# Transposing the inner rows of the experts by DMA instead of on TensorE

## Chip, cores and metric

One core of one Trainium2 chip. The metric is the time of one execution on the device in microseconds. TensorE is called PE (PEld its weight loads), VectorE DVE, ScalarE ACT, GpSimd POOL, SyncE SP; PEq, DVEq and SPq are their sequencers.

## The reference, cut to what matters

Two layers of a gated transformer over x of shape 2 x 1024 x 256, that is 2048 rows of 256 in 16 row tiles of 128. Each layer adds a cross-attention to 77 keys and then a mixture of experts. The change touches only the mixture:

```python
# layer 0: 15 routed experts, 3 chosen per row, and 1 shared expert of 1024 columns
# layer 1: 8 experts, 2 chosen per row, their two gates renormalised
h = gelu(einsum('btd,edf->ebtf', x, W1) + b1)     # 256 -> 512 per routed expert, exact GELU
out = einsum('ebtf,efd->ebtd', h, W2) + b2        # 512 -> 256
y = einsum('ebtd,bte->btd', out, gated)           # gated: the chosen gates, else 0
x = x + tanh(g_ffn[L]) * (y ...)                  # layer 0 also: + shared expert + its input
```

## The kernel before, in words

The whole program is unrolled. For each layer it runs `attention`, `route`, `experts` and `combine`, in blocks with a barrier between. `route` sorts the pairs of row and expert into tiles of 128 slots that all belong to one expert: 62 tiles in layer 0 and 39 in layer 1, whatever the data (`routed_tiles`). It leaves tables of the row of each slot, the place of each slot's result, and the expert of each tile (`self.eid`), and it starts the gathers of the first four tiles. In layer 0 the shared expert runs inside `route` (class `Dense`).

`experts` (L1018) works tile by tile. fp32 operands are split in two fp16 halves (high = rounded value, low = the rest); each product is three matmuls: high x high weight, high x low weight, low x high weight. For tile t:

- `gather` on POOL (L785): 128 rows of x from DRAM into `xin`, four buffers (XB = 4).
- `turn_x` on PE (L1091): two fp32 transposes into `ps_x`. ACT rounds them into `xh` (L1143, `columns_high`), DVE takes the rest into `xl` (L1175, `columns_low`).
- `hidden` on PE (L1100): 6 matmuls, 128 rows x 512 columns, into `ps_h`, one buffer.
- `bias_hidden` on DVE (L1185): adds the bias row of the tile's expert, into `h_pre`, one buffer. Its expert number is read from memory into a register ahead of it (L1179). In layer 1 the biases of all experts lie in SBUF; in layer 0 (`streamed`) SP loads the row, spread over 128 partitions, into one of three buffers `b1` (L1062), again after reading the expert number (L1059).
- `active` on ACT (L1149): GELU into `h`, two buffers.
- `turn_h` on PE (L1109): four fp32 transposes of `h` into `ps_t`, one buffer.
- `hidden_high` on ACT (L1155) and `hidden_low` on DVE (L1193): the halves `hh` and `hl`, out of `ps_t`.
- `rows_out` on PE (L1118): 12 matmuls into `ps_y`. `keep` on DVE (L1202) adds the output bias into `y`, and POOL stores the rows by an indirect DMA (L1074).

PE's order in one round is hidden(t+2), turn_h(t+1), rows_out(t), turn_x(t+4). DVE's is bias_hidden(t+2), hidden_low(t+1), keep(t), columns_low(t+4). ACT's is hidden_high(t+1), active(t+2), columns_high(t+4). These orders are written out by hand; each engine works its own in order and waits on semaphores. `Dense` uses the same pattern (its rounding of SBUF values on ACT is L1446, its GELU L1439) and is not changed. L403 is an elementwise DVE operation in the preparation of keys. The weights are picked by a register with the expert number (`e_of`, L1129 for PE).

## Time and profile before

| | us |
|---|---|
| median of 3 runs | 845.36 (844.22 to 849.46) |
| the profiled execution's own time | 847.52 |
| its span, first to last instruction | 845.8 |

The span is what the rows below are measured in. It was at a mean granted clock of 0.939 of TensorE's full speed. A row of the timeline gives the start, the duration, the engine, the line, the operation, what it writes and reads, and in brackets how long the engine had been idle and what released it.

### The profile page before, as it was taken

What the parts mean: (1) busy time and instruction counts of PE and PEld (TensorE: products, weight loads), DVE (VectorE), ACT (ScalarE), POOL (GpSimd) and SP (SyncE); (2) the same over time, 40 slices, a digit from 0 to 9 for tenths busy, and PEclk for the clock granted to TensorE, in tenths of its full rate; (3) what the DMA queues carried; (4) which work ended last, traced back from release to release, by engine and by line L of the source; (5) the groups of instructions that cost most, each with busy time, mean ns of one, the idle gap of its engine ahead of it and who ended that gap; (6) DMA issues with size and microseconds to landing.
All of it is one profiled execution on the core that took longest, in us unless ns stands there. A gap on an engine that the chain in (4) does not pass through costs nothing. (4 is left out here: it accounts for less than half of the span.)

```text
span 845.8 us, 17227 instructions
## 1 busy us (share of the span) xinstructions
PE 744.2 (88%) x5328; PEld 571.1 (68%) x5328; DVE 569.1 (67%) x1191; ACT 404.7 (48%) x833; POOL 388.6 (46%) x419
## 2 busy tenths in 40 slices
PE   4699999699997999999999679499998159999977
PEld 2578888556664777777777448388887137777756
DVE  2678888799862666666666354379998756666643
ACT  2166666466673444444444414176776114444434
POOL 2535563545545456565665200434453335665630
PEclk9999999989998999999999867799999569999998
DMA  5103222141435545554545362113323312222219
GB/s 167 53 27 94 94 89 94 57 151 56 129 116 162 149 161 166 158 167 155 165 158 166 108 207 75 50 35 114 103 95 100 156 38 70 83 81 83 83 57 299
DMA packets 53345, 96.59 MB, mean 114 GB/s; under 512 B 9383, under 2 KB 32299, under 8 KB 53133
## 3 DMA queue, kind: packets, MB, share of 16 engines
q1 hardware_dynamic: 43564, 69.00, 26.0%
q0 software_dynamic: 9696, 26.49, 9.2%
q8 instruction: 50, 0.82, 0.4%
q14 instruction: 35, 0.28, 0.1%
HBM read 75.88 MB, written 19.58 MB: 113 GB/s over the span
## 5 line engine op out<-in xcount | busy, mean ns | idle before, releaser
L1074 POOL DMA_INDIRECT expert_rows_out<-l_e_y,dest_of_slot x101 | 99.7, 987 | 123.2 <-DVE l_e_y L1202 123.2
L1118 PE MATMUL l_e_ps_y<-weights,l_e_hh 128*128 x808 | 137.8, 273 | 0.4 <-DVE l_e_hl L1193 0.4
L1155 ACT CAST l_e_hh<-l_e_ps_t 128x512 f16<-128x512 f32 x101 | 59.1, 585 | 137.1 <-PE l_e_ps_t L1109 137.1
L1100 PE MATMUL l_e_ps_h<-weights,l_e_xh 128*128 x404 | 122.0, 384 | 2.6 <-DVE l_e_h_pre L1185 2.0
L785 POOL DMA_INDIRECT l_xin<-rows_normalised,row_of_slot x101 | 99.0, 981 | 42.7 <-issue 36.4
L1118 PE MATMUL l_e_ps_y<-weights,l_e_hl 128*128 x404 | 110.1, 273 | 0.0
L1193 DVE TENSOR_TENSOR l_e_hl<-l_e_ps_t,l_e_hh 128x512 f16<-128x512 f32 x101 | 69.9, 692 | 32.5 <-ACT l_e_hh L1155 32.3
L1118 PEld LDWEIGHTS l_e_ps_y<-weights,l_e_hh 128*128 128x128 f16 x808 | 79.0, 98 | 9.0 <-issue 0.9
L620 PE MATMUL l_ps_ta<-l_vals,weights 128*128 128x102 f32 (+1 forms) x640 | 78.0, 277 | 0.0
L1100 PE MATMUL l_e_ps_h<-weights,l_e_xl 128*128 x202 | 77.6, 384 | 0.0
L620 PEld LDWEIGHTS l_ps_ta<-l_vals,weights 128*128 128x128 f32 (+1 forms) x640 | 74.1, 192 | 0.2
L523 POOL TENSOR_TENSOR rstd<-rstd,neg_half 128x1 f32<-128x1 f32 x32 | 21.3, 666 | 113.7 <-DVE rstd L685 106.2
L1149 ACT ACTIVATE l_e_h<-l_e_h_pre 128x512 f32<-128x512 f32 x101 | 63.9, 633 | 6.7 <-DVE l_e_h_pre L1185 6.7
L1143 ACT CAST l_e_xh<-l_e_ps_x 128x256 f16<-128x256 f32 x101 | 37.5, 372 | 59.4 <-PE l_e_ps_x L1091 59.4
L1469 POOL TENSOR_TENSOR d_hl<-d_h,d_hh 128x512 f16<-128x512 f32 x32 | 44.0, 1376 | 43.7 <-ACT d_hh L1446 43.6
L1185 DVE SCALAR_TENSOR_TENSOR l_e_h_pre<-l_e_ps_h,l_e_b 128x512 f32<-128x512 f32 x62 | 42.9, 692 | 31.4 <-PE l_e_ps_h L1100 31.4
L1109 PEld LDWEIGHTS l_e_ps_t<-ident,l_e_h 128*128 128x128 f32 x404 | 50.2, 141 | 20.1 <-ACT l_e_h L1149 0.9
L712 DVE TENSOR_REDUCE l_smax<-l_ps_s 128x16 f32<-128x1232 f32 x32 | 45.8, 1431 | 25.1 <-PE l_ps_s L547 25.1
L1109 PE MATMUL l_e_ps_t<-ident,l_e_h 128*128 128x128 f32 x404 | 60.7, 273 | 0.4 <-DVE l_e_hl L1193 0.4
L1100 PEld LDWEIGHTS l_e_ps_h<-weights,l_e_xh 128*128 128x128 f16 x404 | 39.7, 98 | 30.3 <-issue 5.5
L1175 DVE TENSOR_TENSOR l_e_xl<-l_e_ps_x,l_e_xh 128x256 f16<-128x256 f32 x101 | 42.9, 425 | 18.3 <-ACT l_e_xh L1143 11.5
L1291 PE MATMUL l_c_ps_mix<-weights,l_c_diag 128*128 128x256 f32 x160 | 41.6, 428 | 13.5 <-DMA weights<-expert_rows_out 13.5
(206 smaller groups left out, 1559.4 us busy)
## 6 DMA issues: line engine op xcount, KB each, us to landing
weights<-in_weights SPq DMA_DIRECT2D x32, 512.0 KB, 3.8
l_e_b<-in_biases SPq DMA_DIRECT2D x62, 256.0 KB, 3.3
d_stage<-in_weights SPq DMA_DIRECT2D x18, 512.0 KB, 4.2
weights<-expert_rows_out SPq DMA_DIRECT2D x16, 384.0 KB, 5.1
rows_normalised<-l_rows_n SPq DMA_DIRECT2D x32, 128.0 KB, 1.7
weights<-expert_rows_out SPq DMA_DIRECT2D x16, 256.0 KB, 5.9
weights<-in_biases SPq DMA_DIRECT2D x1, 3072.0 KB, 11.0
x_all<-in_x SPq DMA_DIRECT2D x4, 512.0 KB, 7.5
```

What stands on the lines that cost most here:

```text
L620: mm = nc.tensor.matmul(ps_av[:, w0:w0 + VW, :].rearrange("p h e -> p (h e)"), probs_t[0:chunk_rows(c), c, :], vals[0:chunk_rows(c), n // ...
L712: nc.vector.tensor_reduce(smax[:, a % 2], scores, AX_X, ALU.max).then_inc(smax_done, 1)
L785: self.nc.gpsimd.indirect_dma_start(self.xin[:, a % XB, :], None, self.xd, bass.IndirectOffsetOnAxis(ap=self.row_of_slot[:, a:a + 1], axis ...
L1074: nc.gpsimd.indirect_dma_start(self.yg, bass.IndirectOffsetOnAxis(ap=self.dest_of_slot[:, c:c + 1], axis=0), y[:, c % 2, :], None).then_in ...
L1100: mm = nc.tensor.matmul(ps_h[:], part[:, t % 2, c, :], weight(t, w, c * HID, HID), start=(c == 0 and part is xh and w == 0), stop=(c == DC ...
L1109: mm = nc.tensor.transpose(ps_t[:, c * P:(c + 1) * P], h[:, t % 2, c * P:(c + 1) * P], self.ident[:])
L1118: mm = nc.tensor.matmul(ps_y[:, t % 2, 0:D], part[:, t % 2, c, :], weight(t, w, DC * HID + c * D, D), start=(c == 0 and part is hh and w = ...
L1149: nc.scalar.activation(h[:, t % 2, :], h_pre[:], ACT.Gelu).then_inc(h_ready, 1)
L1155: nc.scalar.copy(hh[:, t % 2].rearrange("p c t -> p (c t)"), ps_t[:]).then_inc(hh_ready, 1)
L1175: nc.vector.tensor_tensor(xl[:, t % 2].rearrange("p c t -> p (c t)"), ps_x[:, t % 2, 0:D], xh[:, t % 2].rearrange("p c t -> p (c t)"), ALU ...
L1193: nc.vector.tensor_tensor(hl[:, t % 2].rearrange("p c t -> p (c t)"), ps_t[:], hh[:, t % 2].rearrange("p c t -> p (c t)"), ALU.subtract).t ...
L1469: self.nc.gpsimd.tensor_tensor(self.hl[:, i % self.HB, :], self.h[:, i % 2, :], self.hh[:, i % self.HB, :], ALU.subtract).then_inc(self.hl ...
```

## The change

The four transposes on PE and their PSUM buffer go. ACT rounds `h` as it lies, rows on partitions, into the first half of `h_parts`; DVE puts the rest into the second half; then one transposing DMA on SP's queue turns both halves (128 x 1024 fp16) into `h_t`, three buffers. `rows_out` reads them there. Each tile's GELU, rounding and low half now stand in one round; `rows_out` follows three tiles behind `hidden` (LEAD = 3) instead of two. `ps_h` has two buffers. SP no longer loads the bias rows: ACT does, each right behind a GELU, three ahead of the first columns. On POOL the store of tile a - 8 follows the gather of tile a. The diff, cut to its core:

```diff
--- before.py
+++ after.py
@@ -1021,6 +1021,7 @@
         n_exp = E + shared
         N = routed_tiles(L)
         streamed = shared > 0
+        LEAD, HT = 3, 3
         pre = f"l{L}_e_"
         sem = lambda name: self.sem(pre + name)
         with ExitStack() as tmp:
@@ -1029,17 +1030,18 @@
             xin = self.xin
             xh, xl = sb("xh", [P, 2, DC, P], F16), sb("xl", [P, 2, DC, P], F16)
             h = sb("h", [P, 2, HID], F32)
-            hh, hl = sb("hh", [P, 2, HC, P], F16), sb("hl", [P, 2, HC, P], F16)
+            h_parts, h_t = sb("h_parts", [P, 2, 2, HID], F16), sb("h_t", [P, HT, 2, HC, P], F16)
             y = sb("y", [P, 2, D], F32)
             h_pre = sb("h_pre", [P, HID], F32)
             BB = 3
             if streamed:
                 b1 = sb("b1", [P, BB, HID], F32)
                 b2 = self.out_bias_table(E)
-            ps_x, ps_h, ps_t, ps_y = psb("ps_x", [P, 2, 512]), psb("ps_h", [P, HID]), psb("ps_t", [P, HID]), psb("ps_y", [P, 2, 512])
+            ps_x, ps_h, ps_y = psb("ps_x", [P, 2, 512]), psb("ps_h", [P, 2, HID]), psb("ps_y", [P, 2, 512])
             x_turned, xh_ready, xl_ready = sem("x_turned"), sem("xh_ready"), sem("xl_ready")
             h_done, h_biased, h_ready = sem("h_done"), sem("h_biased"), sem("h_ready")
-            h_turned, hh_ready, hl_ready = sem("h_turned"), sem("hh_ready"), sem("hl_ready")
+            hh_ready, hl_ready = sem("hh_ready"), sem("hl_ready")
+            h_turned = [sem(f"h_turned{u}") for u in range(HT)]
             y_done, y_ready = sem("y_done"), sem("y_ready")
             x_in = self.x_in
             y_stored = [sem(f"y_stored{u}") for u in range(2)]
@@ -1052,24 +1054,26 @@
             def out_bias_row(e):
                 return b2[:, bass.ds(e - shared, 1), :].rearrange("p e n -> p (e n)") if streamed else bias_row(e, HID, D)
 
-            if streamed:
-                @block.sync
-                def _(sp):
-                    for t in range(N):
-                        e = sp.value_load(self.eid[0:1, t:t + 1], min_val=shared, max_val=n_exp - 1)
-                        if t >= BB:
-                            sp.wait_ge(h_biased, t - BB + 1)
-                        sp.dma_start(b1[:, t % BB, :], ins["biases0"][bass.ds(e, 1), 0:HID].broadcast_to([P, HID])).then_inc(b1_in[t % BB], 16)
+            @block.sync
+            def _(sp):
+                def turn_h(t):
+                    sp.wait_ge(hl_ready, t + 1)
+                    if t >= HT:
+                        sp.wait_ge(y_done, t - HT + 1)
+                    sp.dma_start_transpose(h_t[:, t % HT].rearrange("p w c t -> p (w c) t"),
+                                           h_parts[:, t % 2].rearrange("p w n -> p (w n)")).then_inc(h_turned[t % HT], 16)
+
+                for t in range(N):
+                    turn_h(t)
 
             @block.gpsimd
             def _(pool):
-                for n in range(N + 1):
-                    if n + XB < N:
-                        a = n + XB
+                for a in range(XB, N + XB + LEAD + 1):
+                    if a < N:
                         pool.wait_ge(x_turned, a - XB + 1)
                         self.gather(a)
-                    if n >= 1:
-                        c = n - 1
+                    if a >= XB + LEAD + 1:
+                        c = a - XB - LEAD - 1
                         pool.wait_ge(y_ready, c + 1)
                         nc.gpsimd.indirect_dma_start(self.yg, bass.IndirectOffsetOnAxis(ap=self.dest_of_slot[:, c:c + 1], axis=0),
                                                      y[:, c % 2, :], None).then_inc(y_stored[c % 2], 16)
@@ -1093,46 +1097,37 @@
 
                 def hidden(t):
                     pe.wait_ge(xl_ready, t + 1)
-                    if t >= 1:
-                        pe.wait_ge(h_biased, t)
+                    if t >= 2:
+                        pe.wait_ge(h_biased, t - 1)
                     for c in range(DC):
                         for part, w in ((xh, 0), (xh, 1), (xl, 0)):
-                            mm = nc.tensor.matmul(ps_h[:], part[:, t % 2, c, :], weight(t, w, c * HID, HID),
+                            mm = nc.tensor.matmul(ps_h[:, t % 2, :], part[:, t % 2, c, :], weight(t, w, c * HID, HID),
                                                   start=(c == 0 and part is xh and w == 0), stop=(c == DC - 1 and part is xl))
                     mm.then_inc(h_done, 1)
 
-                def turn_h(t):
-                    pe.wait_ge(h_ready, t + 1)
-                    if t >= 1:
-                        pe.wait_ge(hl_ready, t)
-                    for c in range(HC):
-                        mm = nc.tensor.transpose(ps_t[:, c * P:(c + 1) * P], h[:, t % 2, c * P:(c + 1) * P], self.ident[:])
-                    mm.then_inc(h_turned, 1)
-
                 def rows_out(t):
-                    pe.wait_ge(hl_ready, t + 1)
+                    pe.wait_ge(h_turned[t % HT], 16 * (t // HT) + 16)
                     if t >= 2:
                         pe.wait_ge(y_ready, t - 1)
                     for c in range(HC):
-                        for part, w in ((hh, 0), (hh, 1), (hl, 0)):
-                            mm = nc.tensor.matmul(ps_y[:, t % 2, 0:D], part[:, t % 2, c, :], weight(t, w, DC * HID + c * D, D),
-                                                  start=(c == 0 and part is hh and w == 0), stop=(c == HC - 1 and part is hl))
+                        for part, w in ((0, 0), (0, 1), (1, 0)):
+                            mm = nc.tensor.matmul(ps_y[:, t % 2, 0:D], h_t[:, t % HT, part, c, :], weight(t, w, DC * HID + c * D, D),
+                                                  start=(c == 0 and part == 0 and w == 0), stop=(c == HC - 1 and part == 1))
                     mm.then_inc(y_done, 1)
 
                 e_of[0] = pe.value_load(self.eid[0:1, 0:1], min_val=shared, max_val=n_exp - 1)
                 turn_x(0)
                 turn_x(1)
-                for t in range(-2, N):
-                    if t + 2 < N:
-                        hidden(t + 2)
-                    if t + 3 < N:
-                        e_of[t + 3] = pe.value_load(self.eid[0:1, t + 3:t + 4], min_val=shared, max_val=n_exp - 1)
-                    if 0 <= t + 1 < N:
-                        turn_h(t + 1)
+                for t in range(-LEAD, N):
+                    a = t + LEAD
+                    if a < N:
+                        hidden(a)
+                    if a + 1 < N:
+                        e_of[a + 1] = pe.value_load(self.eid[0:1, a + 1:a + 2], min_val=shared, max_val=n_exp - 1)
                     if t >= 0:
                         rows_out(t)
-                    if t + 4 < N:
-                        turn_x(t + 4)
+                    if a + 2 < N:
+                        turn_x(a + 2)
 
             @block.scalar
             def _(act):
@@ -1144,25 +1139,32 @@
 
                 def active(t):
                     if t >= 2:
-                        act.wait_ge(h_turned, t - 1)
+                        act.wait_ge(hl_ready, t - 1)
                     act.wait_ge(h_biased, t + 1)
                     nc.scalar.activation(h[:, t % 2, :], h_pre[:], ACT.Gelu).then_inc(h_ready, 1)
 
                 def hidden_high(t):
-                    act.wait_ge(h_turned, t + 1)
+                    act.wait_ge(h_ready, t + 1)
                     if t >= 2:
-                        act.wait_ge(y_done, t - 1)
-                    nc.scalar.copy(hh[:, t % 2].rearrange("p c t -> p (c t)"), ps_t[:]).then_inc(hh_ready, 1)
-
+                        act.wait_ge(h_turned[(t - 2) % HT], 16 * ((t - 2) // HT) + 16)
+                    nc.scalar.copy(h_parts[:, t % 2, 0, :], h[:, t % 2, :]).then_inc(hh_ready, 1)
+
+                def bias_in(t):
+                    e = act.value_load(self.eid[0:1, t:t + 1], min_val=shared, max_val=n_exp - 1)
+                    nc.scalar.dma_start(b1[:, t % BB, :], ins["biases0"][bass.ds(e, 1), 0:HID].broadcast_to([P, HID])).then_inc(b1_in[t % BB], 16)
+
+                if streamed:
+                    for t in range(BB):
+                        bias_in(t)
                 columns_high(0)
                 columns_high(1)
-                for t in range(-2, N):
-                    if 0 <= t + 1 < N:
-                        hidden_high(t + 1)
-                    if t + 2 < N:
-                        active(t + 2)
-                    if t + 4 < N:
-                        columns_high(t + 4)
+                for a in range(N):
+                    active(a)
+                    if streamed and a + BB < N:
+                        bias_in(a + BB)
+                    hidden_high(a)
+                    if a + 2 < N:
+                        columns_high(a + 2)
 
             @block.vector
             def _(dve):
@@ -1182,15 +1184,13 @@
                         dve.wait_ge(h_ready, t)
                     if streamed:
                         dve.wait_ge(b1_in[t % BB], 16 * (t // BB) + 16)
-                    nc.vector.scalar_tensor_tensor(out=h_pre[:], in0=ps_h[:], scalar=1.0 / WSCALE,
+                    nc.vector.scalar_tensor_tensor(out=h_pre[:], in0=ps_h[:, t % 2, :], scalar=1.0 / WSCALE,
                                                    in1=b1[:, t % BB, :] if streamed else bias_row(e_of[t], 0, HID),
                                                    op0=ALU.mult, op1=ALU.add).then_inc(h_biased, 1)
 
                 def hidden_low(t):
                     dve.wait_ge(hh_ready, t + 1)
-                    if t >= 2:
-                        dve.wait_ge(y_done, t - 1)
-                    nc.vector.tensor_tensor(hl[:, t % 2].rearrange("p c t -> p (c t)"), ps_t[:], hh[:, t % 2].rearrange("p c t -> p (c t)"),
+                    nc.vector.tensor_tensor(h_parts[:, t % 2, 1, :], h[:, t % 2, :], h_parts[:, t % 2, 0, :],
                                             ALU.subtract).then_inc(hl_ready, 1)
 
                 def keep(t):
@@ -1206,15 +1206,16 @@
                     dve.wait_ge(self.biases_in, 16)
                 columns_low(0)
                 columns_low(1)
-                for t in range(-2, N):
-                    if t + 2 < N:
-                        bias_hidden(t + 2)
-                    if 0 <= t + 1 < N:
-                        hidden_low(t + 1)
+                for t in range(-LEAD, N):
+                    a = t + LEAD
+                    if a < N:
+                        bias_hidden(a)
                     if t >= 0:
                         keep(t)
-                    if t + 4 < N:
-                        columns_low(t + 4)
+                    if a < N:
+                        hidden_low(a)
+                    if a + 2 < N:
+                        columns_low(a + 2)
         self.gather_ctx.close()
 
 
```

## Rows read from the trace of the kernel before

**Rows 1.** The page: PE's share, its granted clock in 40 slices, SP's DMA queue.

```profile
PE 744.2 (88%) x5328; PEld 571.1 (68%) x5328; DVE 569.1 (67%) x1191; ACT 404.7 (48%) x833; POOL 388.6 (46%) x419
...
PEclk9999999989998999999999867799999569999998
...
q1 hardware_dynamic: 43564, 69.00, 26.0%
```

**Rows 2.** Windows of both expert stages: busy us (instructions), granted clock, DMA share, GB/s.

```profile
281.00:469.00 188.00, 187.87 (x1378) 140.16 (x1377) 127.97 (x229) 85.18 (x172) 111.16 (x114) 1.00 0.50 159
696.00:816.00 120.00, 120.00 (x883) 89.96 (x884) 81.96 (x147) 54.80 (x111) 67.62 (x69) 1.00 0.23 77
```

**Rows 3.** Timeline of one tile in layer 0: start, duration, engine, line, operation.

```profile
379.81 0.69 DVE L1185 SCALAR_TENSOR_TENSOR l_e_h_pre<-l_e_ps_h,l_e_b 128x512 f32<-128x512 f32 x1 [0.47 <-PE l_e_ps_h L1100]
...
380.24 0.58 ACT L1155 CAST l_e_hh<-l_e_ps_t 128x512 f16<-128x512 f32 x1 [1.36 <-PE l_e_ps_t L1109]
...
380.72 0.63 ACT L1149 ACTIVATE l_e_h<-l_e_h_pre 128x512 f32<-128x512 f32 x1
380.86 0.69 DVE L1193 TENSOR_TENSOR l_e_hl<-l_e_ps_t,l_e_hh 128x512 f16<-128x512 f32 x1 [0.36 <-ACT l_e_hh L1155]
...
382.18 0.42 DVE L1175 TENSOR_TENSOR l_e_xl<-l_e_ps_x,l_e_xh 128x256 f16<-128x256 f32 x1
...
382.87 0.60 PE L1109 MATMUL l_e_ps_t<-ident,l_e_h 128*128 128x128 f32 x4
383.07 0.69 DVE L1185 SCALAR_TENSOR_TENSOR l_e_h_pre<-l_e_ps_h,l_e_b 128x512 f32<-128x512 f32 x1 [0.47 <-PE l_e_ps_h L1100]
383.30 0.27 PE L1118 MATMUL l_e_ps_y<-weights,l_e_hh 128*128 x1
```

**Rows 4.** The page's costliest groups: count, busy us, mean ns of one, idle before.

```profile
L1185 DVE SCALAR_TENSOR_TENSOR l_e_h_pre<-l_e_ps_h,l_e_b 128x512 f32<-128x512 f32 x62 | 42.9, 692 | 31.4 <-PE l_e_ps_h L1100 31.4
...
L1109 PE MATMUL l_e_ps_t<-ident,l_e_h 128*128 128x128 f32 x404 | 60.7, 273 | 0.4 <-DVE l_e_hl L1193 0.4
```

**Rows 5.** DVE's groups by shape: an elementwise product of two SBUF operands.

```profile
L403 DVE TENSOR_TENSOR l_kt<-l_kt,l_valid 128x308 f32<-128x308 f32 x2 | 1.0, 481 | 4.7 <-ACT l_kt L369 4.7
```

**Rows 6.** Timeline of the start of layer 0's expert stage.

```profile
269.30 0.80 ACT L1143 CAST l_e_xh<-l_e_ps_x 128x256 f16<-128x256 f32 x2 [7.84 <-PE l_e_ps_x L1091]
...
273.05 0.69 DVE L1185 SCALAR_TENSOR_TENSOR l_e_h_pre<-l_e_ps_h,l_e_b 128x512 f32<-128x512 f32 x1 [2.50 <-PE l_e_ps_h L1100]
273.77 0.63 ACT L1149 ACTIVATE l_e_h<-l_e_h_pre 128x512 f32<-128x512 f32 x1 [3.67 <-DVE l_e_h_pre L1185]
```

**Rows 7.** Timeline of the shared expert: ACT's GELU and the rounding of its result.

```profile
260.11 0.69 ACT L1439 ACTIVATE d_h<-d_ps_h,d_b 128x512 f32<-128x512 f32 x1 [1.27 <-PE d_ps_h L1401]
...
260.83 0.62 ACT L1446 CAST d_hh<-d_h 128x512 f16<-128x512 f32 x1
```

**Rows 8.** L1179 and L1184 in the same tile: ns min/median/max, first and last start.

```profile
L1179 DVEq TENSOR_LOAD <-expert_of_tile x1: 304/304/304, 382.2 to 382.2; - x1
...
L1184 DVEq EVENT_SEMAPHORE  x1: 50/50/50, 382.8 to 382.8; - x1
```

**Rows 9.** SP's lines L1059 and L1062 over the run, same columns as rows 8.

```profile
L1059 SPq TENSOR_LOAD <-expert_of_tile x62: 262/269/466, 267.6 to 459.7; - x62
...
L1062 SPq DMA_DIRECT2D l_e_b<-in_biases x62: 337/338/357, 268.6 to 462.6; - x62
```

**Rows 10.** The page's DMA issues: count, KB each, us from issue to landing.

```profile
l_e_b<-in_biases SPq DMA_DIRECT2D x62, 256.0 KB, 3.3
...
rows_normalised<-l_rows_n SPq DMA_DIRECT2D x32, 128.0 KB, 1.7
```

**Rows 11.** Timeline: last output bias of layer 0, first bias and last output bias of layer 1.

```profile
476.92 0.42 DVE L1202 SCALAR_TENSOR_TENSOR l_e_y<-l_e_ps_y,xt_all 128x256 f32<-128x256 f32 x1 [1.24 <-PE l_e_ps_y L1118]
...
692.41 0.69 DVE L1185 SCALAR_TENSOR_TENSOR l_e_h_pre<-l_e_ps_h,weights 128x512 f32<-128x512 f32 x1 [1.85 <-PE l_e_ps_h L1100]
...
820.23 0.43 DVE L1202 SCALAR_TENSOR_TENSOR l_e_y<-l_e_ps_y,weights 128x256 f32<-128x256 f32 x1 [1.26 <-PE l_e_ps_y L1118]
```

## The prediction

> **What bounds the kernel now.** I read the page first: TensorE (PE) is busy for 88% of the span [rows 1]. Then the windows of the steady part of the two expert stages, where the change lies [rows 2]: PE is busy 187.87 of 188.00 us in layer 0 and 120.00 of 120.00 us in layer 1, at a granted clock of 1.00 (2.4 GHz), VectorE (DVE) 127.97 and ScalarE (ACT) 85.18 of the 188. So PE alone sets the pace there; DVE and ACT have gaps.
>
> The timeline of one tile [rows 3] gives the pace: the bias addition of L1185 starts at 379.81 and again at 383.07 us, a period of 3.26 us. What the change takes from PE is the inner turn of L1109, four transposes: they start at 382.87 and the next work starts at 383.30, so 0.43 us of PE's time per tile. There are 404 / 4 = 101 tiles, 62 of layer 0, which add a streamed bias, and 39 of layer 1 [rows 4], hence 101 x 0.43 = 43.4 us. Without it PE needs 3.26 - 0.43 = 2.83 us per tile. That is the most that can be won; the question is what is late next.
>
> **The change, part by part: the new loop of DVE and ACT.** Before, the two turns cut the work into pieces: in one round DVE adds the bias of tile t+2 but takes the low half of tile t+1, whose values ACT rounded already. After it, DVE's program order for a round is: bias of tile a, output bias of tile a-3, low half of tile a, low columns of tile a+2, and then the bias of a+1. The low half of a needs ACT's high half of a, this needs GELU of a, and this needs the bias of a, which DVE has just made. DVE works in order, so the bias of a+1 cannot start before this whole chain is through. No buffer depth helps; ps_h, now double, only lets PE run ahead. The chain, term by term:
> - bias of a on DVE: 0.69 us [rows 3]
> - handover to ACT: 273.05 + 0.69 = 273.74, GELU at 273.77: 0.03 [rows 6]
> - GELU: 0.63 [rows 3]
> - handover to the next ACT instruction: 260.11 + 0.69 = 260.80, the rounding at 260.83: 0.03 [rows 7]
> - rounding 512 columns, now out of SBUF: 0.62, from L1446, which reads SBUF as the new one does [rows 7]; from PSUM it took 0.58
> - handover to DVE: 380.24 + 0.58 = 380.82, next at 380.86: 0.04 [rows 3]
> - low half on DVE: 0.69. It reads SBUF instead of PSUM. The nearest SBUF row, L403, takes 481 ns for 308 columns [rows 5]; the PSUM rows take 0.42 us for 256 and 0.69 for 512, 1.05 ns per column more, and the line through them gives 0.48 for 308 [rows 3]. So I see no discount.
> - from the start of the low columns to the start of the next bias: at least 0.71. The low columns take 0.42, but behind them stands the reading of the tile's expert number (L1179): it starts at 382.2, just behind the start of L1175 at 382.18, takes 304 ns and two steps more, and the wait of L1184 follows at 382.8 for 50 ns [rows 8]. So a bias can't start before 382.89 or so. Today this hides in the 0.47 us in which DVE waits for PE anyway [rows 3].
>
> The output bias (0.42) and ACT's high columns (0.40, [rows 6]) fit into the gaps. Sum: 0.69 + 0.03 + 0.63 + 0.03 + 0.62 + 0.04 + 0.69 + 0.71 = 3.44 us. That is 0.18 more than the 3.26 of today: the new bound of layer 1 is not PE but this loop.
>
> **Bias rows on ACT's queue (layer 0 only).** bias_in(a+3) stands between GELU of a and the rounding of a, in the middle of the chain. ACT's DMA issues are not in this trace. SP's for the same transfer are [rows 9]: for the first, which waited for nothing, the reading of the expert number starts at 267.6 and the DMA at 268.6, 0.34 long, together 1.35 us; that reading took 0.466 where the median is 0.269, so 1.15 us, and 0.01 for the wait behind: 1.16. I assume that ACT's sequencer works through it while GELU runs, as DVE's does at L1179, so the chain lengthens by 1.16 + 0.01 - (0.63 + 0.03) = 0.51, say 0.52: 3.96 us per tile. The least is 0 (issue wholly beside GELU: 3.44), the most is the whole 1.16 (the reading waits for GELU to end: 4.6). I take 0.52, as rows 8 show the same reading start beside a running instruction. Three of these also stand ahead of ACT's first columns: 3 x 1.1 us from about 267.6, so to 270.9, where the first columns started at 269.30 [rows 6]: 1.6 us later.
>
> **The transposing DMA.** 128 partitions x 1024 halves = 256 KB per tile on SP's queue. Nothing like it is in the trace. Its place in the schedule: the parts buffer has two slots, so the rounding of a waits for the transfer of a-2. From the start of that rounding to the end of the low half is 0.62 + 0.04 + 0.69 = 1.35, with handovers 1.44; so a transfer time L asks for a period of (1.44 + L) / 2. It is hidden up to L = 2 x 3.44 - 1.44 = 5.4 us in layer 1 and 2 x 3.96 - 1.44 = 6.5 us in layer 0. Bounds: below, the 128 KB store lands in 1.7 us; a plain load of the same 256 KB lands in 3.3 us [rows 10]; above, eight 128 x 128 blocks one behind the other at 1.7 us each, 13.6 us. I take 3.3, the row of the same size: hidden. Behind it on SP nothing else waits any more. The DMA engines were busy 0.50 of 3.26 us in layer 0 and 0.23 in layer 1 [rows 2]; at 3.96 us per tile some 2.3 us of all sixteen are free for 256 KB, and the plain 256 KB would want about 0.8 (q1: 69.00 MB in 26.0% of 845.8 us [rows 1], 314 GB/s while busy). Room for a transfer up to nearly three times less efficient.
>
> Rounding and low half still work on 512 columns each; only their source moved. Gathers are asked for by the same event, the turn of the tile four before, so they cost nothing new: POOL is busy 111 of 188 us [rows 2], and gets a longer round. The store of a tile's rows now follows three tiles behind; nobody waits for it before the stage's end.
>
> **Fill and drain.** After the last bias: chain to the low half 2.73, transfer 3.3, output rows 1.3 (12 matmuls, taken at the 0.109 from one start to the next that the four transposes show [rows 3]), handovers 0.1, output bias 0.42: 7.9 us in all. Layer 0 ran from its first bias at 273.05 to the end of the last output bias at 477.34, 204.3 us; layer 1 from 692.41 to 820.66, 128.3 us [rows 6, 11]. New: 1.6 + 61 x 3.96 + 7.9 = 251.1 us and 38 x 3.44 + 7.9 = 138.6 us. That is +46.8 and +10.3, together +57.1 us.
>
> **PE's clock.** PE would be busy 2.83 of 3.96 us in layer 0. The expert stages have it at full speed, and slices in which PE has gaps show 5 to 8 tenths, a mean of its two levels, 1.2 and 2.4 GHz [rows 1]. Should the clock fall in the loop, PE's work for a tile doubles to 5.7 us, and PE is then busy throughout and the bound; 5 us of that cost 5 x (1 - 3.96 / 5.7) = 1.5 us. A few such stretches lie within the range; at 1.2 GHz throughout it would be 62 x 1.7 = 105 us, which I hold unlikely, since a PE that falls behind is busy without a gap, as in the windows at full clock.
>
> The sum against the profiled execution: 847.5 + 57 = 905 us (its span is 845.8, 1.7 us lie around it). It took 2.2 us more than the median of the runs, 845.4, so against the median: 903 us. Own range of this case: 871 (ACT's issue hidden, 62 x 0.52 = 32 less) to 943 (0.64 more in 62 tiles).
>
> **A rule against this change.** The trace has the turn of one 128 x 128 fp32 block on PE at 273 ns, with 0.11 us between starts [rows 3, 4]. The Trainium skill (VectorE: DVE Perf Modes, "The three transpose paths") gives 1309 ns for one 128 x 128 block turned by DMA, against 390 ns on TensorE. By that page, if the eight blocks go one after another, a tile's transfer is an estimated 10.5 us and the period 6.0. The Trainium skill (Advanced Engine Details and Errata, "X-Bar Transpose (TRN2)") says instead that such DMAs are as fast as regular ones, which would leave my sum as it is. No row here decides.
>
> **The rivals.**
> A. The transfer is the bound. Against: plain transfers of this size land in 3.3 us. For: a turn writes 2-byte pieces to all partitions, and the trace has none. Decides above 5.4 us. At L = 8: period 4.7, 101 x 1.44 + 10 = +155, 1001 us. At 13.6: period 7.5, +430, 1280 us.
> B. The change is faster: DVE and ACT keep up and PE stays the bound at 2.83 us. Gain 43.4, less 1.6 at the start and some 2 x 3.3 at the drains (the transfer): 845.4 - 35 = 810 us. It decides if the chain closes in under 2.83 us, that is 0.61 shorter than its rows; only an expert number read for free (0.29) and a low half at half its time (0.35) together would do it.
> C. No change: the chain closes at about 3.26 in both layers, ACT's issue hidden: 845 us. Needs 0.18 off the sum, and all of the 0.52.
> D. The call doesn't turn by blocks but copies element by element. q1's 43564 packets took 26.0% of 16 engines' 845.8 us, 81 ns each [rows 1]; 131072 elements over 16 engines at that are 660 us per tile, some 67 ms in all. Its number would show at once.
>
> **How the numbers follow.** Forecast 0.55, A 0.34 (some 0.22 of it under 1070 us), D 0.02, C 0.06, B 0.03. A measurement of this kernel tells about 1% from no change. Faster: B, 0.03. Same: C, 0.06. Slower: 0.91. The range of 8 in 10 runs from 862 to 1070: the forecast whole, the near part of A.
>
> **What would show it.** Right: PE idle for 0.6 us per tile in layer 1 and over 1 us in layer 0; the period of L1185's successor 3.44 and 3.96; DVE's low half waiting for ACT; the reading of the expert number ending just ahead of each bias; ACT's rounding starting 1.2 us after GELU in layer 0 and 0.66 in layer 1; transfers landing under 5.4 us. Wrong: the rounding waiting for the DMA (A), or a PE without gaps (B).

## The result: 5% slower, and the profile after

The changed kernel took 893.78 us (median of 4 runs, 890.22 to 894.38), the kernel before 846.56 us in the same comparison; the ratio is 1.052, with a 95% interval of 1.048 to 1.056. The forecast was 903 us, against a before of 845.4. The profiled execution took 890.22 us with a span of 888.4, so 42.6 us more span than before.

The windows of the steady part of the two expert stages of the changed kernel, with the columns of [rows 2]:

```profile
281.00:505.00 224.00, 172.38 (x1140) 109.50 (x1140) 117.25 (x229) 87.38 (x173) 108.20 (x110) 1.00 0.87 200
735.00:855.00 120.00, 109.73 (x716) 68.57 (x715) 73.63 (x144) 55.81 (x110) 67.25 (x67) 1.00 0.76 154
```

PE, which had no gap in [rows 2], is busy 172.4 of 224 us in layer 0 and 109.7 of 120 in layer 1, still at full clock. DVE and ACT are not full either: 117 and 87 of 224. When no engine is full, a chain that goes round several of them may be what sets the pace. The DMA share went from 0.50 to 0.87 and from 0.23 to 0.76; that turned out to matter next.

The timeline of one round of layer 0 after the change, which answers to [rows 3]:

```profile
403.46 0.69 DVE L1187 SCALAR_TENSOR_TENSOR l_e_h_pre<-l_e_ps_h,l_e_b 128x512 f32<-128x512 f32 x1
...
404.25 0.63 ACT L1144 ACTIVATE l_e_h<-l_e_h_pre 128x512 f32<-128x512 f32 x1 [1.55 <-DVE l_e_h_pre L1187]
...
405.11 0.34 ACTq L1154 DMA_DIRECT2D l_e_b<-in_biases  x1
405.55 0.62 ACT L1150 CAST l_e_h_parts<-l_e_h 128x512 f16<-128x512 f32 x1 [0.67 <-ACT l_e_h L1144]
...
406.20 0.69 DVE L1193 TENSOR_TENSOR l_e_h_parts<-l_e_h,l_e_h_parts 128x512 f16<-128x512 f32 x1 [1.72 <-ACT l_e_h_parts L1150]
...
406.81 0.42 DVE L1177 TENSOR_TENSOR l_e_xl<-l_e_ps_x,l_e_xh 128x256 f16<-128x256 f32 x1
407.33 0.69 DVE L1187 SCALAR_TENSOR_TENSOR l_e_h_pre<-l_e_ps_h,l_e_b 128x512 f32<-128x512 f32 x1
```

The chain can be read off from top to bottom: bias 403.46, GELU 404.25, rounding 405.55, low half 406.20, next bias 407.33, a period of 3.87 us here. Between GELU, which ends at 404.88, and the rounding at 405.55 stands the DMA issue of the bias row, from 405.11 to 405.45. In this round DVE waits 1.72 us for ACT. In the whole window it waited 103.3 us for it, and PE 50.6 us for the low columns.

From the starts of these four operations in all rounds but the first and last four of a layer, the steps are, as means and in brackets as medians, beside those of the forecast:

| step, us | forecast | layer 0 | layer 1 |
|---|---|---|---|
| bias to GELU | 0.72 | 0.79 (0.79) | 0.79 (0.79) |
| GELU to rounding | 1.18 / 0.66 | 1.37 (1.38) | 0.73 (0.66) |
| rounding to low half | 0.66 | 0.65 (0.65) | 0.65 (0.65) |
| low half to next bias | 1.40 | 1.10 (1.08) | 1.14 (1.11) |
| period | 3.96 / 3.44 | 3.91 (3.89) | 3.31 (3.21) |

Mean and median periods further down are worked out in the same way. In layer 1 the mean lies above the median, because most rounds are alike and a few are longer. Two of DVE's biases and the rounding between them, in layer 1:

```profile
760.91 0.69 DVE L1187 SCALAR_TENSOR_TENSOR l_e_h_pre<-l_e_ps_h,weights 128x512 f32<-128x512 f32 x1
...
762.69 0.62 ACT L1150 CAST l_e_h_parts<-l_e_h 128x512 f16<-128x512 f32 x1 [0.36 <-DMA l_e_h_t<-l_e_h_parts]
...
764.65 0.69 DVE L1187 SCALAR_TENSOR_TENSOR l_e_h_pre<-l_e_ps_h,weights 128x512 f32<-128x512 f32 x1 [0.29 <-issue]
```

The bias before these started at 757.71, so that round took 3.20 us. The one shown takes 3.74, and in it the rounding waited for a transfer. So the closed chain by itself takes 3.21 us in layer 1, which is less than the 3.26 of the kernel before and not the 3.44 of the forecast.

Two terms are off, in opposite directions. How long ACT's sequencer took to read the expert number, over the whole run (columns of [rows 8]):

```profile
L1153 ACTq TENSOR_LOAD <-expert_of_tile x62: 280/490/790, 268.4 to 502.0; - x62
```

ACT's reading of the expert number takes 490 ns in the median, where SP took 269 [rows 9]: 0.22 us of the chain that I had not put there. On DVE the reading hides better than I said. Its row in this round:

```profile
L1181 DVEq TENSOR_LOAD <-expert_of_tile x1: 418/418/418, 406.5 to 406.5; - x1
```

It starts at 406.5, 0.3 us ahead of the low columns' start at 406.81, though it stands behind them in the program: they were already handed to the engine while the low half ran. So the 0.71 us between low columns and bias [rows 8] is not a fixed cost. In the kernel before, the low columns started at 382.18, just behind ACT's high columns, which ran from 381.77 for 0.37 us; the reading in the queue behind them began late for that reason.

The stages as a whole: layer 0 from the first bias at 275.58 (it was 273.05) to the end of the last output bias at 519.01 us, so 41.7 us more than in [rows 6, 11]; layer 1 from 731.38 to 863.80, 132.42 us instead of 128.25. Of the 41.7 us, 2.5 are the later start, 37.3 the 61 periods, and 1.9 the drain (8.0 us from the last bias to the end, 6.1 before). Of the 4.2 in layer 1, 2.4 are the 38 periods and 1.8 the drain. The rest of the program is 3.2 us shorter, most of it (2.7 us) between the two stages, which the change doesn't touch.

The transposing DMA itself, from its line and from the page's count of packets:

```profile
L1063 SPq DMA_TRANSPOSE l_e_h_t<-l_e_h_parts x101: 1232/1235/2005, 278.7 to 858.9; - x101
...
DMA to landing us min/median/max: 2.7/4.1/5.7
```

```profile
DMA packets 159997, 123.02 MB, mean 138 GB/s; under 512 B 116038, under 2 KB 138954, under 8 KB 159788
```

It takes SP 1.24 us to issue and lands after 4.1 us in the median and 5.7 at most, nearly always inside the 5.4 and 6.5 us that the two slots allow by the forecast's periods. At layer 1's real 3.21 us they allow 2 x 3.21 - 1.44 = 5.0 us, which is why a few rounds there waited. The packets under 512 B went from 9,383 to 116,038, some 1,056 for each of 101 turns.

### The profile page after: what moved, and what is told of

It is laid out like the page before. It is cut to its first block and busy times, and to the rows that moved or that the text cites. A ratio compares the mean times of both kernels' runs of the same rounds, so it can differ in the third digit from the quotient of the medians.

```text
span 888.4 us, 16417 instructions
## 1 busy us (share of the span) xinstructions
PE 715.0 (80%) x4924; PEld 517.1 (58%) x4924; DVE 550.8 (62%) x1191; ACT 408.8 (46%) x833; POOL 392.0 (44%) x419
## 2 busy tenths in 40 slices
DMA packets 159997, 123.02 MB, mean 138 GB/s; under 512 B 116038, under 2 KB 138954, under 8 KB 159788
## 5 line engine op out<-in xcount | busy, mean ns | idle before, releaser
L1193 DVE TENSOR_TENSOR l_e_h_parts<-l_e_h,l_e_h_parts 128x512 f16<-128x512 f32 x101 | 70.1, 694 | 153.3 <-ACT l_e_h_parts L1150 153.3
L1114 PE MATMUL l_e_ps_y<-weights,l_e_h_t 128*128 x1212 | 149.9, 273 | 7.9 <-DMA l_e_h_t<-l_e_h_parts 7.7
L1114 PEld LDWEIGHTS l_e_ps_y<-weights,l_e_h_t 128*128 128x128 f16 x1212 | 110.5, 97 | 54.6 <-issue 39.4
L785 POOL DMA_INDIRECT l_xin<-rows_normalised,row_of_slot x101 | 101.8, 1008 | 51.0 <-issue 34.3
L1150 ACT CAST l_e_h_parts<-l_e_h 128x512 f16<-128x512 f32 x101 | 62.4, 618 | 46.0 <-ACT l_e_h L1144 39.5
L1402 PE MATMUL d_ps_h<-xt_all,weights 128*128 128x512 f16 x192 | 47.8, 387 | 1.8 <-PEq L440 1.1
L1095 PE MATMUL l_e_ps_x<-ident,l_xin 128*128 128x128 f32 x202 | 39.8, 281 | 9.6 <-DMA l_xin<-rows_normalised,row_of_slot 6.6
L716 DVE TENSOR_TENSOR weights<-l_ps_s,l_smax 128x1232 f32<-128x1232 f32 x32 | 46.0, 1436 | 0.6
```

Of the source, the lines that this page charges most:

```text
L716: nc.vector.tensor_tensor(probs[:, a % 2].rearrange("p (q h) k -> p q h k", q=NQ), scores, smax[:, a % 2].unsqueeze(3).broadcast_to([P, NQ ...
L785: self.nc.gpsimd.indirect_dma_start(self.xin[:, a % XB, :], None, self.xd, bass.IndirectOffsetOnAxis(ap=self.row_of_slot[:, a:a + 1], axis ...
L1114: mm = nc.tensor.matmul(ps_y[:, t % 2, 0:D], h_t[:, t % HT, part, c, :], weight(t, w, DC * HID + c * D, D), start=(c == 0 and part == 0 an ...
L1150: nc.scalar.copy(h_parts[:, t % 2, 0, :], h[:, t % 2, :]).then_inc(hh_ready, 1)
L1193: nc.vector.tensor_tensor(h_parts[:, t % 2, 1, :], h[:, t % 2, :], h_parts[:, t % 2, 0, :], ALU.subtract).then_inc(hl_ready, 1)
L1402: mm = nc.tensor.matmul(self.ps_h[:, i % 2, :], weight(i, w, c * HID + hc * P, P), b.xt[:, part, c, g * GROUP * P:(g + 1) * GROUP * P], st ...
```

## The experiments

My theory after the result: the closed round of DVE and ACT (bias, GELU, rounding, low half) sets the period, lengthened in layer 0 by ACT's reading and issue. The rival: the transfers set it, by latency or by the engines' time. Ratios are to the kernel before, with 95% intervals.

**bias_late: the bias load at the end of ACT's round.**

```diff
                     active(a)
-                    if streamed and a + BB < N:
-                        bias_in(a + BB)
                     hidden_high(a)
                     if a + 2 < N:
                         columns_high(a + 2)
+                    if streamed and a + BB < N:
+                        bias_in(a + BB)
```

> The changed kernel with ACT's bias load moved from between GELU and rounding to the end of ACT's round. Loop theory (the period is the chain bias, GELU, rounding, low half, back to the bias; in layer 0 ACT's reading and DMA issue lengthen it by the 0.64 us between 1.37 and 0.73 us from GELU to rounding): layer 0's period falls from 3.91 to about 3.27 us, 61 x 0.64 = 39 us less, 855 us; layer 1 stays at 3.2 to 3.3. Rival, the transfers are the bound in layer 0 (the DMA engines are 0.87 busy there, 3.4 us of each 3.91): the period stays at 3.4 to 3.9 us, 863 to 894 us, and ACT's rounding waits for the transfer instead.

Measured: 882.4 us, 1.040 (1.035 to 1.045), which lies in the rival's band. The median round of layer 0 fell to 3.12 us, somewhat below the 3.27 of the loop theory, but the mean stayed at 3.77, since some rounds took up to 5.7. Three of DVE's biases and a rounding of ACT's in the timeline of bias_late:

```profile
401.26 0.69 DVE L1187 SCALAR_TENSOR_TENSOR l_e_h_pre<-l_e_ps_h,l_e_b 128x512 f32<-128x512 f32 x1
...
404.37 0.69 DVE L1187 SCALAR_TENSOR_TENSOR l_e_h_pre<-l_e_ps_h,l_e_b 128x512 f32<-128x512 f32 x1
...
410.07 0.69 DVE L1187 SCALAR_TENSOR_TENSOR l_e_h_pre<-l_e_ps_h,l_e_b 128x512 f32<-128x512 f32 x1
```

```profile
408.40 0.62 ACT L1150 CAST l_e_h_parts<-l_e_h 128x512 f16<-128x512 f32 x1 [2.62 <-DMA l_e_h_t<-l_e_h_parts]
```

One round of 3.11 us, then one of 5.70, in which the rounding waited 2.62 us for a transfer. The window of layer 0 and the turn's line of bias_late:

```profile
281.00:500.00 219.00, 183.07 (x1166) 112.58 (x1166) 118.70 (x233) 88.92 (x176) 111.33 (x112) 0.98 1.09 208
```

```profile
DMA to landing us min/median/max: 2.7/4.7/8.4
```

The DMA share of the window is 1.09 (this count can pass 1, so it does not tell how near to a limit the engines are) and the slowest turn lands after 8.4 us instead of 5.7. Two slots allow 2 x 3.12 - 1.44 = 4.8 us. So a second bound stands right behind the first: the transfers of layer 0 don't keep up with a loop of 3.12 us. Whether that is their latency with two slots or the time of the DMA engines, this run alone does not tell; staggered, plain_copy and no_bias_loads bear on it.

**deep_buffers: more slots on both sides of the transfer.**

```diff
-        LEAD, HT = 3, 3
+        LEAD, HT, HP = 3, 4, 3
...
-            h_parts, h_t = sb("h_parts", [P, 2, 2, HID], F16), sb("h_t", [P, HT, 2, HC, P], F16)
+            h_parts, h_t = sb("h_parts", [P, HP, 2, HID], F16), sb("h_t", [P, HT, 2, HC, P], F16)
```

> The changed kernel with three slots instead of two for the halves ahead of the transfer and four instead of three behind it. Loop theory: no wait on the chain goes away but the few for a transfer (ACT's rounding 3.1 us, PE 7.7 us in all), so within 1% of the changed kernel, 888 to 896 us. Rival, transfer latency sets the period: clearly faster, by 20 us or more.

Measured: 888.0 us, 1.048 (1.044 to 1.052). Layer 0 took 243.7 us as against 243.4, layer 1 130.0 as against 132.4: a few waits for late transfers went, no more. In layer 0 the latency of the transfer is not what set the changed kernel's period. In layer 1 the 38 periods took 122.3 us in all, as many as in the kernel before, so the closed chain alone costs nothing there; the 1.8 us that are left are the drain.

**turn_twice: each tile is turned a second time into a spare buffer.**

```diff
+                    sp.dma_start_transpose(h_spare[:, t % 2].rearrange("p w c t -> p (w c) t"),
+                                           h_parts[:, t % 2].rearrange("p w n -> p (w n)")).then_inc(h_turned[t % HT], 16)
                     sp.dma_start_transpose(h_t[:, t % HT].rearrange("p w c t -> p (w c) t"),
```

The waits for the turn count both (32 instead of 16 per tile).

> The changed kernel with each tile turned twice, the first time into a spare buffer that nobody reads. If the busy share of the DMA engines is real work (a turn adds 0.87 x 3.91 - 0.50 x 3.26 = 1.77 us of all sixteen per tile in layer 0 and 0.76 x 3.31 - 0.23 x 3.26 = 1.77 in layer 1), two turns need 5.2 us in layer 0 and 4.3 in layer 1: periods of at least that, about 80 + 40 us more, 1010 us. If the share counts mostly waiting and the loop stays the bound: landing later by one issue (1.24 us), still about hidden, 894 to 910 us.

Measured: 964.2 us, 1.136 (1.127 to 1.145). Mean periods 4.93 us in layer 0 (5.2 expected) and 3.80 in layer 1 (4.3). That is 5 and 12% less than the product of share and period says, and far from the 894 to 910 us of a share that counts mostly waiting. Turning another 256 KB added 1.0 us to the mean round of layer 0. The edit also makes each slot wait for two transfers instead of one, so this run alone does not part the engines' time from latency.

**no_bias_loads: the bias rows of the first three tiles used for all.**

```diff
                     active(a)
-                    if streamed and a + BB < N:
-                        bias_in(a + BB)
                     hidden_high(a)
...
-                        dve.wait_ge(b1_in[t % BB], 16 * (t // BB) + 16)
+                        dve.wait_ge(b1_in[t % BB], 16)
```

> The changed kernel, but layer 0's bias rows are loaded for the first three tiles only and used again for all others (part of the computation left out). It takes 256 KB per tile off the DMA engines and the reading and issue off ACT. If DMA work is what held layer 0 once the load was moved: no long rounds are left, every round takes the 3.2 us of the chain as in layer 1, 61 x 3.2 + 8 = 203 us, total 852 us. If something else in layer 0 held it: the mean period stays near 3.8, 885 us.

Measured: 855.5 us, 1.009 (1.005 to 1.013), and a period of 3.24 us in the mean and 3.11 in the median in layer 0; the longest round took 4.40. With 256 KB per tile less and nothing between GELU and rounding, the layer behaves like layer 1. The closed chain alone, at 3.11 us, is shorter here too than the 3.26 of the kernel before. So what made layer 0 slow is the bias load: its reading and issue in the chain, and its bytes beside the turn's.

**read_no_load: as no_bias_loads, but ACT still reads the expert number.**

```diff
                     active(a)
                     if streamed and a + BB < N:
-                        bias_in(a + BB)
+                        act.value_load(self.eid[0:1, a + BB:a + BB + 1], min_val=shared, max_val=n_exp - 1)
                     hidden_high(a)
```

> The changed kernel, ACT still reads the expert number between GELU and rounding, but issues no DMA there (bias rows of the first three tiles used for all; part of the computation left out). If the reading and the issue both stand in the chain: GELU to rounding about 0.9 us (0.5 reading, 0.25 its steps, 0.1 the wait), layer 0's period 3.4 us, 865 us, between the 855 without both and the 894 with both. If the issue alone costs: 0.67 us and 855 us.

Measured: 864.4 us, 1.020 (1.014 to 1.026). From GELU to rounding 0.94 us, a mean period of 3.47. Both the reading and the issue stand in the chain: 0.78 us with neither, 0.94 with the reading, 1.37 with both. These are means, and the first holds waits for transfers (6.5 us in all); by medians it is 0.66, 0.87 and 1.38, so 0.21 us for the reading and 0.51 for the issue. Reading alone costs 9 us in all.

**plain_copy: bias_late with a plain DMA in place of the turning one.**

```diff
-                    sp.dma_start_transpose(h_t[:, t % HT].rearrange("p w c t -> p (w c) t"),
+                    sp.dma_start(h_t[:, t % HT].rearrange("p w c t -> p (w c t)"),
```

> The kernel of bias_late with a plain DMA of the same 256 KB in place of the transposing one, so that the inner rows are moved and not turned (part of the computation left out). If the second bound is bytes: the same mean period near 3.77 us in layer 0, 880 us. If it is the small packets of the turn (256 KB in 1056 packets under 512 B per tile): the engines are relieved by about half of its 1.77 us, no long rounds are left, every round takes the 3.1 to 3.2 us of the chain, about 850 us.

Measured: 842.0 us, 0.994 (0.991 to 0.996), every round of layer 0 at most 3.68 us, a mean of 3.14. The same bytes, 40 us less. Its window and the line of the copy:

```profile
281.00:480.00 199.00, 183.35 (x1219) 116.62 (x1216) 123.64 (x242) 93.47 (x186) 118.36 (x116) 1.00 0.74 238
```

```profile
L1063 SPq DMA_DIRECT2D l_e_h_t<-l_e_h_parts x101: 464/465/529, 280.0 to 815.4; - x101
```

The share fell from 1.09 to 0.74 while the engines moved more, 238 GB/s instead of 208. So it is the turn and not the 256 KB that fills the engines and makes the long rounds. The turn and its small packets come together; which of the two costs the engines the time was not separated.

**change_l1: layer 0 as before, layer 1 as changed.** The edit is one line, which calls the old or the new `experts` by the layer.

> Layer 0's experts as before the change, layer 1's as after it. Layer 1 alone takes 132.4 instead of 128.2 us from first bias to last output bias in the changed kernel, so 847 + 4 = 851 us; by the prediction's sum (period 3.44) it would be 857. If the slowdown came from ACT's bias loads alone, layer 1 would cost nothing: 847.

Measured: 854.5 us, 1.007 (1.004 to 1.010), layer 1 at 135.0 us in its profile. So layer 1, without any bias load, loses a little by itself. Its median round is 3.21 us, under the 3.26 of the kernel before; the 6.7 us are 3.6 in the 38 periods, of which some waited for a transfer, and 3.1 in the drain.

**before_bias_act: the kernel before with its bias loads on ACT's queue.**

```diff
                     if t + 2 < N:
                         active(t + 2)
+                        if streamed and t + 2 + BB < N:
+                            bias_in(t + 2 + BB)
```

> The kernel before with only the bias loads moved from SP's to ACT's queue, between GELU and the rounding of the columns. PE is the bound there and ACT has 1.4 us of slack per tile: no difference but up to 2 us at the stage's start, 847 to 850 us. If a DMA issue on ACT's queue costs by itself wherever it stands, 0.64 us per tile: 887 us.

Measured: 849.8 us, 1.0035 (1.0005 to 1.0065). The first bias starts at 275.50 instead of 273.05 and the median round stays 3.26 us. The same instructions that cost 0.6 to 0.7 us per tile inside the closed round cost nothing where PE is the bound, but for the 2.5 us of the three loads ahead of the first columns.

**staggered: the round cut open in both layers.** Built on deep_buffers.

```diff
-        LEAD, HT = 3, 3
+        LEAD, HT, HP = 4, 4, 3
...
-                for a in range(N):
-                    active(a)
-                    if streamed and a + BB < N:
-                        bias_in(a + BB)
-                    hidden_high(a)
+                for a in range(N + 1):
+                    if a >= 1:
+                        hidden_high(a - 1)
+                    if a < N:
+                        active(a)
                     if a + 2 < N:
                         columns_high(a + 2)
+                    if streamed and a + BB < N:
+                        bias_in(a + BB)
...
                     if a < N:
                         bias_hidden(a)
+                    if 1 <= a <= N:
+                        hidden_low(a - 1)
                     if t >= 0:
                         keep(t)
-                    if a < N:
-                        hidden_low(a)
```

> The same open round in both layers, bias rows loaded at the end of ACT's round. If a second bound, the DMA engines, stands right behind the loop in layer 0 (with the bias load moved the mean period was still 3.77 us): layer 0 stays at about 3.7 us per tile with PE and ACT waiting for transfers, 39 us more than before, layer 1 gains 12: about 875 us. If the loop alone was the bound: 2.83 us in both, about 820 us.

Measured: 868.1 us, 1.025 (1.021 to 1.029). Layer 0 took 242.1 us at a mean period of 3.95, layer 1 114.7 us at 2.79. With the chain open, layer 1 is at PE's 2.83 us. Layer 0 is no faster than with the chain closed. Its window, two waits in it for a DMA, and the turn's landing:

```profile
290.00:490.00 200.00, 158.27 (x1031) 99.17 (x1029) 104.97 (x204) 77.86 (x154) 108.91 (x102) 0.99 1.14 201
```

```profile
DVE l_e_y L1204 <- DMA expert_rows_out<-l_e_y,dest_of_slot: 73.7, 45, 2.9
...
ACT l_e_h_parts L1150 <- DMA l_e_h_t<-l_e_h_parts: 33.8, 41, 1.8
...
DMA to landing us min/median/max: 2.9/8.6/11.2
```

The turns land after 8.6 us in the median instead of 4.1, and more slots on both sides did not make a round shorter than bias_late's 3.77 us. That speaks for the engines' time and against latency as what holds layer 0. But the wait that adds up to most is another one: DVE's output bias waited 73.7 of 200 us for a store of rows to land, with two buffers `y`. Four such buffers were not tried in layer 0, so how much of the 3.95 us hangs on them is open.

**staggered_l1: the open round in layer 1 alone, layer 0 as before.**

> Layer 0's experts as before the change; layer 1 turned by DMA, but with the round cut open: rounding and low half of tile a-1 stand in the round in which bias and GELU of tile a are made, output rows follow four tiles behind, three slots ahead of the transfer and four behind. Loop theory: the chain is open, PE is the bound again at 2.83 us per tile: 38 x 2.83 + 8 = 116 us in layer 1 in place of 128.2, so 835 us, 1.4% faster than before. Rival, layer 1 is held by the transfers (DMA engines 0.76 busy at 3.31): period 3.2 or more, 846 to 852 us.

Measured: 834.8 us, 0.987 (0.983 to 0.991): a little faster than the kernel before, by more than the noise. Its window of layer 1:

```profile
700.00:800.00 100.00, 99.25 (x708) 69.37 (x707) 72.94 (x141) 50.97 (x103) 68.90 (x65) 1.00 0.99 181
```

PE is busy 99.25 of 100 us, the layer takes 114.7 us. The DMA share is 0.99. That is not the engines' limit: the same layer shows 0.87 in staggered's profile, and other windows reach 1.15. PE is the bound here. One of the six runs took 1111 us, at a granted clock of 0.653 where the others had 0.92 to 0.95; the ratio leaves it out.

> The kernel of staggered_l1 once more, since one of its six runs lay at 1111 us. If that was a disturbance from outside: all runs between 830 and 840 us. If the kernel itself stalls now and then: another run far above.

Measured: 834.3 us, 0.985 (0.981 to 0.989), six runs from 830.7 to 836.1. The long run did not come back; what it was stays open.

> staggered_l1 with four buffers instead of two for the rows ahead of their store. There the output bias waited 9.9 us in 100 for a store to land, while PE was busy 99.25 of 100. Loop theory: PE is the bound, so at most a few us at the drain: 832 to 836 us, not to be told from staggered_l1. If the stores held the round: 10 us less, 825 us.

```diff
-            y = sb("y", [P, 2, D], F32)
+            y = sb("y", [P, YB, D], F32)
```

Measured, with YB = 4: 830.3 us, 0.982 (0.977 to 0.986), against 834.3 in the same comparison. The intervals overlap; the step is not settled, but nothing was lost.

## Why the prediction was right, and where it was off

The direction and the total were right, and so was the kind of bound: a loop of DVE and ACT within a tile, which PE now waits for. staggered and staggered_l1 show it as the bound of layer 1, since opening the loop with the transfer left in place took the period from 3.31 to 2.8 us. But the forecast had the loop longer than the 3.26 us of the kernel before in both layers, and that step failed. The closed chain alone takes 3.21 us in layer 1 and 3.11 in layer 0 (no_bias_loads), so it eats what PE saves and, but for a longer drain, costs nothing beyond that. Longer than before is only layer 0's round, by ACT's reading and issue in the chain, and behind these stand the transfers: with the load moved out of the chain but still made, the kernel takes 882.4 us instead of 893.8, with the load left out 855.5. That the total came within 10 us of the forecast is in part luck, since a chain forecast too long and an issue forecast too short cancel.

- **What PE saves, 0.43 us per tile, 2.83 us left.** Right: 2.82 us in layer 1 of staggered_l1.
- **Low half to next bias, 1.40 us.** Too long by 0.26 to 0.30. I took the distance from the start of the low columns to a possible bias [rows 8] as fixed. In the new trace DVE's sequencer had handed the low columns over while the low half still ran, and read the number meanwhile (from 406.5, the low half to 406.89). This term is why 3.44 came out as 3.21, and the forecast's +0.18 us per tile as none.
- **Bias to GELU, 0.72 us.** Too short by 0.07. The row that I took [rows 6] is of the stage's first tile. The first two tiles show 0.72 in the new trace too; from the third on, where the code (of both kernels) waits for a second semaphore ahead of GELU, it is 0.78.
- **ACT's reading and issue, 0.52 us in the chain.** Too short: against layer 1 it was 0.64 by the means and 0.72 by the medians. I took the reading's time from SP [rows 9], and on ACT, begun beside a GELU, it took 0.49 us instead of 0.27; that accounts for the 0.2. That these errors cancel makes the 3.96 of layer 0 look better than its terms (3.91 measured).
- **Layer 1's cost, +10.3 us.** 4.2 in the profile of the change and 6.7 in that of change_l1. The 38 x 0.18 us for the chain were not there. What was is the longer drain (7.8 us instead of 6.0) and, for 2.4 us, rounds that waited for a transfer; deep_buffers takes these away. Rival C had a closed chain of about the old period, and in layer 1 that came true.
- **Layer 0's cost, +46.8 us.** 41.7 measured. The start came 2.5 us later instead of 1.6; the drain, from the last bias, took 7.96 instead of 7.9.
- **The transfer is hidden, 3.3 us to land.** Hidden nearly always in layer 0, right, though it took 4.1 us to land. In layer 1 it showed in a few rounds, 2.4 us in all. deep_buffers, at 1.048 against 1.052, shows how little its latency cost in all.
- **"Room for a transfer up to nearly three times less efficient" than 0.8 us.** This held in the changed kernel, and was the nearest to failing. The turn added 0.87 x 3.91 - 0.50 x 3.26 = 1.77 us of all engines, 2.2 times the plain price. It fitted, but only because the loop was so slow: bias_late took the loop down to 3.12 us and met the transfers at 3.77. A prediction of bias_late by the loop alone was 27 us too low. The copy without the turn (plain_copy) gives the plain price as 0.74 x 3.14 - 0.50 x 3.26 = 0.69 us, near the 0.8.
- **Rival A, the transfer as the bound.** Not in the changed kernel. In the quicker versions of layer 0 that still turn and load (bias_late, staggered) rounds do wait for transfers, and as far as staggered and plain_copy show, more for the engines' time than for latency. I had priced this rival through latency alone.
- **The rule against the change.** The Trainium skill (VectorE: DVE Perf Modes, "The three transpose paths") led to an estimate of 10.5 us for eight blocks one after another; the trace doesn't agree, eight landed in 4.1 us. The Trainium skill (Advanced Engine Details and Errata, "X-Bar Transpose (TRN2)") calls them as fast as regular DMAs; the trace agrees in the median time to land (4.1 us in the changed kernel and in plain_copy), and neither in the issue (1.24 against 0.46 us) nor in the share of the engines (1.09 in bias_late against 0.74 in plain_copy, with the same bytes).
- **Rival B, PE stays the bound.** It became true once the loop was opened in layer 1, with 128.3 - 114.7 = 13.6 us of the 39 x 0.43 = 16.8 us that its transposes took.
- **The clock.** It stayed at 1.00 in both windows; PE's idle time in the rounds did not bring it down.
- **PE's idle time as a sign, 0.6 us per tile in layer 1 and over 1 us in layer 0.** The windows give 0.3 (10.3 of 120 us at 3.31 per round) and 0.9 (51.6 of 224 us at 3.91). In layer 1 the shorter chain leaves less of it.

## What to carry to other kernels

When work leaves the engine that is full, write down for each other engine its program order for one round and look for a chain that leaves it and comes back before its next step: the sum of such a chain is a bound, however idle each engine looks. Then look for what stands in it without need: here a load's reading and issue between two dependent instructions cost 0.7 us per tile, where the chain alone was no longer than a round of the kernel before. To open the chain, let the stage that comes back take the tile of the round before. And price a new transfer twice, by its latency against the slots and by the engines' time against the period: the second bound shows only when the first is gone.

## What the runs showed of the hardware

- A turning DMA of 256 KB between SBUF buffers took SP 1.235 us to issue, a plain one 0.465; they landed after 4.1 us each in the median (the changed kernel and plain_copy), but the turn came in some 1,056 packets under 512 B and added, by share times period, 1.77 us of all sixteen DMA engines, the plain copy 0.69.
- With turn, bias rows, gather and store, 768 KB per tile, the engines moved 208 GB/s at a share of 1.09 (bias_late) and 201 at 1.14 (staggered), and 238 GB/s at 0.74 when nothing was turned (plain_copy).
- Reading a number from SBUF into a register took 0.27 us on SP, 0.30 on DVE and PE, and on ACT it depended on the place: a median of 0.49 between GELU and rounding in the changed kernel (0.28 to 0.79), 0.41 in before_bias_act, 0.30 at the end of the round in bias_late.
- DVE's sequencer ran ahead of its engine by an instruction: its reading began 0.3 us before the instruction ahead of it in the queue had started.
